# Constant matmuls in TensorE's early waits, and the output bias added to the residual rows first

### What does this kernel compute?

```python
h = tok(x)                                  # x (8, 750, 256) -> h (8, 375, 256)
h = h + attn(layernorm(h))                  # 16 heads of 64, causal
h = h + ffn(layernorm(h))
# ffn, for each expert i:
#   a, g = split(x @ w1[i] + b1[i], 2)
#   y    = (a * sigmoid(g)) @ w2[i] + b2[i]
#   out += where(top1 == i, y, 0)
```

### What does the change do?

Ahead of the first vector product TensorE does 36 matmuls of a 128x128 tile of ones with itself into the bank `sB`, whose content nobody reads before it is written again. It does 16 more at each of three points of the lead-in: when the first centring is done, when the scaling is done, and when the second statistics are made. The tile of ones is filled first on VectorE. In `finish` the bias is added to the residual rows (`hb`) ahead of the wait for the down product, and one addition then takes `y_bank` into `yo`. The bank is now free again at `y_ready`, counted from one, and that semaphore also replaces `slots_done` for the weight loads.

```diff
@@ VectorE, start
+            V.memset(ones[:, :], 1.0).then_inc(ones_made, 1)
             V.memset(ones_row[:, :], 1.0).then_inc(ones_made, 1)
...
-            V.memset(ones[:, :], 1.0)
@@ VectorE, table
-            ve.sem_inc(slots_done, 1)
+            ve.sem_inc(y_ready, 1)
@@ VectorE, finish
-                ve.wait_ge(pe_y, s + 1)
                 ve.wait_ge(hs_landed[par], n * 16)
-                V.tensor_tensor(ys[:, :], y_bank[:, 0:D], ew[:, bass.ds(block_col + (B1 + 2 * HID), D)], ALU.add)\
-                    .then_inc(y_biased, 1)
-                ve.wait_ge(y_biased, s + 1)
+                ve.wait_ge(y_ready, s + 1)
+                V.tensor_tensor(hb[:, :], hs[:, par, 0:D], ew[:, bass.ds(block_col + (B1 + 2 * HID), D)], ALU.add)\
+                    .then_inc(h_biased, 1)
                 if not (isinstance(s, int) and s < 2):
                     ve.wait_ge(out_sent[par], 16 * (n - 1))
                 V.tensor_scalar(ids[:, par:par + 1], hs[:, par, D:D + 1].bitcast(I32), again[:, bass.ds(s, 1)], None,
-                                ALU.max).then_inc(slots_done, 1)
-                V.tensor_tensor(yo[:, par, :], ys[:, :], hs[:, par, 0:D], ALU.add).then_inc(y_ready, 1)
+                                ALU.max)
+                ve.wait_ge(h_biased, s + 1)
+                ve.wait_ge(pe_y, s + 1)
+                V.tensor_tensor(yo[:, par, :], y_bank[:, 0:D], hb[:, :], ALU.add).then_inc(y_ready, 1)
@@ TensorE, phase one, for each of the eight places p
+                    if isinstance(b, int) and b < 0 and p in (3, 4, 5):
+                        pe.wait_ge(*{3: (normed, 1), 4: (affine, 1), 5: (stats_made, 2 * NT)}[p])
+                        keep_busy(16)
@@ TensorE, start
-            pe.wait_ge(ones_made, 1)
+            def keep_busy(n):
+
+                for _ in range(n):
+                    mm(sB[:, 0:128], ones[:, :], ones[:, :], True, True)
+
+            pe.wait_ge(ones_made, 2)
+            keep_busy(36)
             pe.wait_ge(vec_landed, 64)
@@ TensorE, down
                 if j == 0 and not (isinstance(s, int) and s == 0):
-                    pe.wait_ge(y_biased, s)
+                    pe.wait_ge(y_ready, s + 1)
```

More of the change, by code:

```diff
@@ L224, in tower @@
         actT_lo = sb("actT_lo", [128, 2, 512], F32R)
-        ys = sb("ys", [128, D])
+        hb = sb("hb", [128, D])
         yo = sb("yo", [128, 2, D])
@@ L277, in tower @@
         slot_rows_made, again_made = sem("slot_rows_made"), sem("again_made")
-        slots_done, weights_ready = sem("slots_done"), sem("weights_ready")
+        weights_ready = sem("weights_ready")
         weights_landed = [sem(f"weights_landed{i}") for i in range(N_EW)]
@@ L289, in tower @@
         pe_actT, actT_hi_taken, actT_lo_taken = sem("pe_actT"), sem("actT_hi_taken"), sem("actT_lo_taken")
-        pe_y, y_biased, y_ready = sem("pe_y"), sem("y_biased"), sem("y_ready")
+        pe_y, h_biased, y_ready = sem("pe_y"), sem("h_biased"), sem("y_ready")
         taken = {
@@ L472, in _ @@
                 done = sp.value_load(endw[0:1, e - N_EW:e - N_EW + 1], min_val=1, max_val=N_SLOTS + 1)
-                sp.wait_ge(slots_done, done)
+                sp.wait_ge(y_ready, done)
                 stand_alone(sp)
@@ L563, in slot @@
             def slot(s, par):
-                pool.wait_ge(y_ready, s + 1)
+                pool.wait_ge(y_ready, s + 2)
                 stand_alone(pool)
@@ L704, in slot @@
                     if not (isinstance(s, int) and s < 2):
-                        ac.wait_ge(y_ready, s - 1)
+                        ac.wait_ge(y_ready, s)
                     load_hs(s, par)
```

### What did one profiled run look like?

The page is one execution under the profiler, slowest core; times in us unless marked ns, Lnnn a source line. Parts: engine busy times, 40 slices in busy tenths (PEclk is TensorE's granted clock), DMA queues, the critical chain, the costliest instruction groups (busy, mean ns, idle before and its releaser), DMA issues. The chain is left out here.

```text
span 990.6 us, 23128 instructions
## 1 busy us (share of the span) xinstructions
PE 924.7 (93%) x6194; PEld 770.2 (78%) x6195; DVE 702.2 (71%) x2386; ACT 501.5 (51%) x1449; POOL 225.8 (23%) x214
## 2 busy tenths in 40 slices
PE   4899999999999999999999999953999999999996
PEld 2777878787887887887887877842888888888885
DVE  4677687778688778778768867745766666666764
ACT  3466667567657657566657667511222222222321
POOL 3435123233132223223222232211001101011011
PEclk9899999999999999999999999976999999999998
DMA  8057556245346344444435335567929477881110
GB/s 285 22 185 241 158 164 199 58 159 190 96 127 195 121 130 155 145 124 149 159 99 188 127 96 191 185 252 300 343 89 341 175 305 281 313 327 46 35 36 6
DMA packets 73785, 168.31 MB, mean 170 GB/s; under 512 B 11435, under 2 KB 33714, under 8 KB 70648
## 3 DMA queue, kind: packets, MB, share of 16 engines
q1 hardware_dynamic: 56448, 146.15, 42.3%
q0 software_dynamic: 8064, 13.26, 4.4%
q10 hardware_dynamic: 9208, 8.21, 2.9%
HBM read 104.00 MB, written 64.55 MB: 170 GB/s over the span
## 5 line engine op out<-in xcount | busy, mean ns | idle before, releaser
L623 ACT ACTIVATE probs<-probs,nmax 125x125 f32<-125x125 f32 (+2 forms) x384 | 188.2, 495 | 12.5 <-DVE nmax L877 12.5
L517 POOL TENSOR_TENSOR raw<-raw,raw_hi 128x512 fp32r<-128x512 f32 x96 | 121.5, 1286 | 251.4 <-DVE nmax L877 251.4
L679 ACT ACTIVATE sg<-gs 128x512 f32<-128x512 f32 x62 | 39.2, 632 | 198.7 <-DVE gs L1095 198.7
L888 DVE TENSOR_SCALAR probs<-probs,rinv 125x125 f32<-125x125 f32 (+2 forms) x384 | 111.5, 347 | 4.5
L579 ACT ACTIVATE aT_hi<-pv 128x375 fp32r<-128x375 f32 x64 | 31.0, 485 | 164.2 <-PE pv L1290 164.2
L1139 PE MATMUL aux<-nT_hi,wq_hi 128*128 128x376 f32 x256 | 97.5, 381 | 1.5 <-DVE nT_lo L772 1.5
L1290 PE MATMUL pv<-probsT,vv 125*64 125x375 f32 (+2 forms) x768 | 95.4, 382 | 1.2 <-ACT probsT L579 1.2
L1139 PE MATMUL aux<-ew,actT_hi 128*128 x496 | 95.7, 291 | 0.5 <-DVE ys L1107 0.5
L566 POOL DMA_INDIRECT out_rows<-yo,ids x31 | 30.2, 974 | 281.8 <-DVE yo L1114 273.0
L1290 PEld LDWEIGHTS pv<-probsT,vv 125*64 125x64 f32 x768 | 49.8, 136 | 52.2 <-issue 41.3
L1139 PE MATMUL aux<-nT_hi,wq_lo 128*128 128x376 f32 x256 | 86.2, 337 | 0.0
(11 more groups left out here) (212 smaller groups left out, 2456.3 us busy)
## 6 DMA issues: line engine op xcount, KB each, us to landing
raw<-in_w SPq DMA_DIRECT2D x96, 256.0 KB, 3.9
expert_w_hi<-raw_hi SPq DMA_DIRECT2D x96, 256.0 KB, 2.6
expert_w_lo<-raw SPq DMA_DIRECT2D x96, 256.0 KB, 3.0
ew<-expert_w_hi SPq DMA_DIRECT2D x8, 3072.0 KB, 10.9
ew<-expert_w_lo SPq DMA_DIRECT2D x8, 3072.0 KB, 10.3
ew<-in_b SPq DMA_DIRECT2D x8, 1024.0 KB, 4.7
xT_in<-in_xT SPq DMA_DIRECT2D x8, 750.0 KB, 5.1
hs<-token_rows ACTq DMA_DIRECT2D x31, 130.0 KB, 2.2
```

Source lines behind the costliest of these rows:

```text
L517: pool.tensor_tensor(raw[:, i, :].bitcast(F32R), raw[:, i, :], raw_hi[:, i, :].bitcast(F32), ALU.subtract).then_inc(chunk_lo_made, 1)
L623: last = nc.scalar.activation(s, s, ACT.Exp, bias=nmax[:, h % 4, t:t + 1], scale=-1.0, accum_out=rsum[:, h % 4, t:t + 1])
L679: nc.scalar.activation(sg[:, j, :], gs[:, j, :], ACT.Sigmoid).then_inc(gated, 1)
L888: last = V.tensor_scalar(s, s, rinv[:, h % 4, t:t + 1], None, ALU.mult)
```

### How long did it take before?

| what | value |
|---|---|
| time, median of 3 runs | 996.54 us (996.51 to 997.61) |
| profiled execution, its own time | 992.43 us |
| its span | 990.6 us |
| TensorE busy (PE) | 924.7 us, 93% |
| VectorE busy (DVE) | 702.2 us, 71% |
| ScalarE busy (ACT) | 501.5 us, 51% |
| TensorE busy from 720 to 740 us | 20.00 us |
| twelve first projection matmuls (q, k) | 29.05 to 32.80 us |
| twelve such matmuls a little later | 37.14 to 39.30 us |
| last convolution tile read (u) | 17.02 us |
| wait of TensorE ahead of the transposes | 9.1 us, once |

### What was predicted before the run?

The prediction took TensorE, 93% to 100% busy between lead-in and tail, to bound the kernel. Its terms, 1.8 + 0.3 + 0.8 = 2.9 us saved, gave 993.6 us, range 992.3 to 996.0.

### Faster or slower?

About level: a run takes 0.47% less time than it did.

| what | before | after |
|---|---|---|
| median of 5 executions | 996.55 us (996.51 to 997.61) | 991.39 us (990.62 to 993.49) |
| ratio, 95% interval | | 0.9953 (0.9938 to 0.9968) |
| execution whose trace is read | 992.43 us, span 990.6 us | 993.0 us, span 991.3 us |

The kernel became faster by 5.2 us, or 3.2 to 6.2 us by the interval. The last row of the table is the first thing to read: the traced execution of before was 4 us faster than any of its timed ones, and that of after is slower than three of its other four. The two traces therefore come from unlike ends of two spreads, and by their spans the change would have cost 0.7 us.

The account below looks back on a forecast made before the run.

Parts of the forecast that it names:

- the kernel would be faster, by the lead-in: Lead-in before the attention stage: ending it earlier makes the kernel faster, to 993.6 us; chance of faster 0.70.
- The sum: Whole kernel: 1.8 us from first convolution and vector products, 0.3 from transposes, 0.8 from projections, together 2.9 us.
- the first 36 save 1.5 to 2.0 us: Start of lead-in: if the clock is up, first convolution saves 1.5 us, two vector products some 0.5 us.
- They ended ahead of the vectors, as forecast: Start of lead-in: 36 new products take at most 4 us, end before vectors land at 6.41 us, delay nothing.
- the 1.8 us of the sum: Start of lead-in: the sum's term for first convolution and vector products, whose range was 1.5 to 2.0 us.
- the three bursts hold 2.4 GHz: Idle time before the transposes: if bursts hold 2.4 GHz, transposes save 0.3 us and 0.8 to 0.9 of projections counts.
- the values waited for `wq_lo` as forecast: Behind the projections: values wait for wq_lo until 31.82 us, so only 0.8 to 0.9 of 1.6 us counts.
- the bias change comes out even: Last slots and tail: wait in the last slot but one 0.6 us longer, end behind the last matmul 0.6 us earlier.
- 0.6 us forecast: Last slot but one: TensorE's wait for ys now lasts until yo is done, 0.6 us later.
- an earlier end of the lead-in carries to the end of the kernel nearly whole: Between lead-in and tail: TensorE is 93% to 100% busy, so an earlier lead-in end carries to the end nearly whole.

### Why was the prediction wrong in its size?

The main cause of the measured gain is TensorE's clock in the lead-in, the part ahead of the first attention scores. Constant matmuls in its waits let more of the lead-in run at 2.4 GHz, and what the lead-in gains is not lost later: in eight traces of these kernels the first scores start anywhere from 32.44 to 38.55 us, and from there to the end it is always 954.9 to 957.2 us. Each block of constant matmuls alone makes the kernel 1.9 us faster (both ratios 0.9981, intervals 0.9967 to 0.9996 for the three bursts and 0.9968 to 0.9994 for the first 36), and the bias change alone does nothing that can be measured (0.9993, 0.9977 to 1.0009). With 48 instead of 36 constant matmuls at the start the first eight convolution matmuls took 1.96 us instead of 3.4 to 3.8 us, the first scores started at 32.44 us, and the kernel took 990.31 us, 0.9950 (0.9932 to 0.9967) of the time before.

Point by point:

- That the kernel would be faster, by the lead-in, was right. The sum was 2.9 us, to 993.6 us; the first measurement was 5.2 us, to 991.39 us, below the range. The step that failed is the base of the sum: the terms were taken from one traced execution and subtracted from the median of others. That execution had taken 992.43 us where the timed ones had taken 996.51 to 997.61 us, as the times of the kernel before show. In it the sixteen later convolution matmuls were at full rate (3.72 us), so the sum put what they could gain at nothing. In another execution of the same kernel, of 996.21 us, they took 5.55 us, and the first scores started at 37.77 us instead of 35.67 us. With the bias change alone, which leaves the lead-in as it was, they took 6.24 us, and the first scores started at 38.55 us. Such executions spend 2 to 3 us more ahead of the first scores than the sum could give back. That the timed executions of the kernel before in the first measurement were of this kind is inferred from their times, as none of them was traced.
- That the first 36 save 1.5 to 2.0 us, by the first convolution and the vector products, was a condition taken as the likeliest case, and the largest term of the sum. They ended ahead of the vectors, as forecast. But in three traces that hold them the first eight convolution matmuls took 3.75 to 3.78 us, against 3.39 to 3.78 us in the four traces without them. In one of the three the clock rose for the vector products and fell again. With 48 the condition held, and there the term was too small: the first transpose started at 23.46 us instead of 26.09 us, 2.6 us earlier. That the 36 alone gained 1.9 us, near the 1.8 us of the sum, does not confirm the path that was forecast, which no trace of them shows.
- That the three bursts hold 2.4 GHz, so that 0.3 us of the transposes and 0.8 us of the projections count, was right in the first trace after: from the first transpose to the first scores it took 8.23 us instead of 9.58 us, a gain of 1.35 us against 1.1 us, and the values waited for `wq_lo` as forecast. It took 8.99 us in the second trace of the changed kernel and 8.98 us with 48, because the clock fell within the projections, and 8.85 us with the bursts alone. In the four traces without bursts it took 9.44 to 10.08 us. So the bursts shorten this stretch in every trace, by 0.95 us in the mean of four against four.
- That the bias change comes out even was right: the wait in the last slot but one grew by 0.46 us (0.6 us forecast), the tail shrank by 0.62 us.
- That an earlier end of the lead-in carries to the end of the kernel nearly whole was right over the eight traces, but not for a single pair: the pause between the phases took 1.21 us longer in one trace after, which hid the 1.08 us of the lead-in.

Two things stay open. The gain was 5.2 us in the first measurement (0.9953, 0.9938 to 0.9968) and 2.1 us in a later one with twelve executions of the changed kernel (0.9979, 0.9966 to 0.9991). The forecast of 2.9 us lies between them. Why the two differ was not found; the five executions of the changed kernel in the first measurement had a mean granted clock of 0.977 to 0.980, the later twelve one of 0.972 to 0.979. And no trace of a kernel with 36 matmuls in the first block shows the convolutions at full rate from the start, so where the 36 bring their 1.9 us is not shown; that they act as the 48 do, in some executions, is an inference.

The Trainium skill, "TensorE: Matmul & The Clock Gate", section "What's actually happening", says that the same kernel has more or fewer matmuls at half rate at its start from one run to the next. The traces agree: 5.55 us and 3.72 us for the same sixteen matmuls of the same kernel.

### What carries over to other kernels?

Compare the time of the traced execution with the timed ones before building a sum on its rows: if it lies 4 us outside them, its stages are not those of the median. A gain that rests on the granted clock can differ from one execution to the next (the first scores of the changed kernel started at 34.59 us in one trace and at 37.35 us in another), so measure it over many executions and give its terms as ranges. Where TensorE's first work waits for a load, let constant matmuls fill the wait up to that work: here 48, which left no wait, took 990.31 us, and 36, which left 1.0 to 1.6 us, took 994.2 us on the same chip (991.39 us in the first measurement). Whether the filled wait or the twelve matmuls more did it was not separated.

### What did the runs show that was not expected?

- One unchanged kernel on one core took 992.75 to 1000.31 us in 35 executions, 0.8%. Half rate explains most of the 3.9 us between the spans of two of its traces: 2.1 us up to the first scores, by the convolutions, and 1.2 us behind the first up product of phase two. The other 0.5 us lie between these two points.
- The granted clock fell soon after TensorE had taken up work in one execution of the changed kernel. TensorE had idled for 1.56 us; the first vector products then ran at full rate (1.12 us for two matmuls that take 2.04 us at half rate), but the granted clock was 0.50 from 10 to 15 us, though TensorE was busy for 4.38 of these 5 us.
- The printed clock of the first stretches does not show the level there: from 10 to 15 us the windows of the kernel before print 1.00 in the execution of 996.21 us, in which the first eight convolution matmuls took 3.78 us:

```profile
10.00:15.00 5.00, 4.38 (x11) 2.99 (x10) 0.85 (x2) 5.00 (x8) 3.60 (x2) 1.00 1.03 397
```

The length of equal matmuls tells it: 472 ns each in these eight, 232 to 245 ns at full rate.
